# Attention loop: each pair of transposed scores issued ahead of the plain scores

**Profile.** One profiled execution on the slowest core, in us unless ns is written; L12 is line 12 of the kernel. 1 busy time (PEld: TensorE's weight loads), 2 busy tenths in 40 slices (PEclk: granted clock), 3 DMA queues, 4 the chain that ended last, 5 costly groups with the idle time before them and its releaser, 6 DMA issues.

```text
span 929.8 us, 12342 instructions
## 1 busy us (share of the span) xinstructions
PE 803.6 (86%) x4033; PEld 329.8 (35%) x4033; DVE 701.5 (75%) x1221; ACT 429.2 (46%) x582; POOL 427.4 (46%) x640
## 2 busy tenths in 40 slices
PE   3999999950999779997898898988898799979995
PEld 1555555520443343443343312111123244334442
DVE  6885839660998557789656699999995788868886
ACT  5778383750333214343121377776764344334341
POOL 0587869898111103864384875953811011111111
PEclk9999999985999999999999999998999899999999
DMA  9755543432000022000043002313522000010001
GB/s 362 220 147 155 149 124 96 123 111 85 1 1 0 1 106 98 1 1 1 5 89 44 23 22 47 66 33 41 52 24 23 1 1 1 1 45 0 0 0 45
DMA packets 49333, 54.48 MB, mean 59 GB/s; under 512 B 11660, under 2 KB 40316, under 8 KB 49276
## 3 DMA queue, kind: packets, MB, share of 16 engines
q1 hardware_dynamic: 41980, 47.86, 18.9%
q0 software_dynamic: 7296, 5.91, 3.9%
HBM read 41.02 MB, written 2.10 MB: 46 GB/s over the span
## 4 chain that ended last, share of the span: by engine, by line
PE 26%; issue 25%; POOL 22%; DVE 16%; DMA 6%; SPq 4%; ACT 2%; DVEq 0%; POOLq 0%; ACTq 0%
DVE work L1251 9%; PE ps L1474 5%; PE ps L1329 5%; POOL work L518 5%; PE ps L1330 5%; PE ps L1331 5%; PE ps L1590 3%; POOL work L494 3%; DMA work<-in_gate_w 3%; DMA work<-in_up_w 3%; POOL work L508 2%; POOL work L504 2%; POOL wf L497 2%; POOL wf L514 2%; PE ps L1563 2%
## 5 line engine op out<-in xcount | busy, mean ns | idle before, releaser
L1474 PE MATMUL ps<-work,wf 128*128 128x512 f16 x896 | 240.2, 393 | 22.5 <-DVE work L1010 9.6
L518 POOL TENSOR_TENSOR work<-work 128x512 f16<-128x512 f32 x56 | 65.0, 1160 | 316.7 <-ACT work L726 316.7
L1101 DVE SCALAR_TENSOR_TENSOR wa<-ps,work,wa 128x512 f32<-128x512 f32 x168 | 125.2, 745 | 55.8 <-PE ps L1474 50.1
L1251 DVE TENSOR_REDUCE work<-ps 128x1 f16<-128x512 f32 x256 | 159.8, 683 | 8.9 <-PE ps L1563 8.8
L767 ACT ACTIVATE wa<-ps 128x1024 f32<-128x1024 f32 x128 | 126.0, 1023 | 57.3 <-PE ps L1576 57.3
L1112 DVE SCALAR_TENSOR_TENSOR wa<-ps,work,wa 128x512 f32<-128x512 f32 x168 | 125.5, 747 | 22.5 <-PE ps L1474 16.3
L1474 PEld LDWEIGHTS ps<-work,wf 128*128 128x128 f16 x896 | 87.4, 100 | 143.1 <-issue 14.4
L717 ACT ACTIVATE wa<-ps,work 128x512 f32<-128x512 f32 x112 | 76.1, 680 | 133.7 <-PE ps L1474 133.7
L1329 PE MATMUL ps<-wa,work 128*128 128x512 f16 (+1 forms) x328 | 121.8, 371 | 4.8 <-DVE wa L851 3.6
L1329 PE MATMUL ps<-wf,work 128*128 128x512 f16 x224 | 85.6, 382 | 44.0 <-POOL work L518 43.8
L1330 PE MATMUL ps<-wa,work 128*128 128x512 f16 (+1 forms) x328 | 121.6, 371 | 0.0
(11 more groups left out here) (141 smaller groups left out, 1175.0 us busy)
## 6 DMA issues: line engine op xcount, KB each, us to landing
work<-in_gate_z SPq DMA_DIRECT2D x28, 128.0 KB, 2.9
work<-in_gate_w SPq DMA_DIRECT2D x28, 128.0 KB, 3.0
work<-in_up_z SPq DMA_DIRECT2D x28, 128.0 KB, 3.0
work<-in_up_w SPq DMA_DIRECT2D x28, 128.0 KB, 3.1
work<-in_down_z SPq DMA_DIRECT2D x28, 128.0 KB, 3.1
work<-in_down_w SPq DMA_DIRECT2D x28, 128.0 KB, 2.2
work<-in_down_s SPq DMA_DIRECT2D x28, 128.0 KB, 2.9
work<-in_qkvw SPq DMA_DIRECT2D x1, 3072.0 KB, 9.9
```

Of the source, the lines that this page charges most:

```text
L518: pool.tensor_tensor(h_t[b][1], h_f[b], h_t[b][0], ALU.subtract).then_inc(hf_lo, 1)
L1101: dve.scalar_tensor_tensor(gate_sum[n % 2], ps[:, (6, 5, 7)[g - 1], :], gate_scale(g, n), gate_sum[n % 2], ALU.mult, ALU.add).then_inc(dve ...
L1251: dve.tensor_reduce(maxima[:, p % 2, at:at + 1], ps[:, r % 3, :], AX, ALU.max).then_inc(max_done, 1)
L1474: mm = pe.matmul(ps[:, bank, :], w[:, g, ib * P:(ib + 1) * P], x_t[part][:, g, :], start=part == 0, stop=part == 1)
```

**Starting point.**

| | before |
|---|---|
| median of 3 runs | 933.74 us (929.04 to 934.32) |
| profiled execution, its own time | 931.58 us |
| its span | 929.8 us |
| TensorE busy | 803.6 us (86%) |
| VectorE busy | 701.5 us (75%) |
| ScalarE busy | 429.2 us (46%) |
| granted TensorE clock, mean | 0.963 |
| maxima, line 1251 (VectorE), 256 | 159.8 us, 683 ns each |
| exponentials, line 767 (ScalarE), 128 | 126.0 us, 1023 ns each |
| plain scores from `work`, line 1563, 224 | 70.3 us |
| transposed scores from `work`, line 1576, 224 | 59.6 us |

**Reference program.**

```python
def _L0_ffn_ref(x):                       # used twice, before and after the attention
    ...
    return jnp.dot(jax.nn.silu(jnp.dot(x, gate_proj)) * jnp.dot(x, up_proj), down_proj)

def _L0_attn_b_ref(x, attn_qkvw, attn_qkvb, attn_ow, attn_ob):
    qkv = x @ attn_qkvw + attn_qkvb
    ...                                   # q, k, v: (2, 32, 512, 16)
    scores = jnp.einsum('bhqd,bhkd->bhqk', q, k) * scale
    probs = jax.nn.softmax(scores, axis=-1)
    ctx = jnp.einsum('bhqk,bhkd->bhqd', probs, v)
    ctx = jnp.transpose(ctx, (0, 2, 1, 3)).reshape(B, S, H)
    return ctx @ attn_ow + attn_ob

x = x + _L0_attn_a_ref(_layernorm(x), ...)
x = x + _L0_ffn_ref(_layernorm(x), ...)
x = x + _L0_attn_b_ref(_layernorm(x), ...)
x = x + _L0_ffn_ref(_layernorm(x), ...)
```

**Modification.** In the first half of each round of the loop the transposed pair of step e is issued before the plain scores of step t rather than after them; in the second half the transposed pair of step e + 1 is issued before the last plain score rather than after it. The number of instructions and their waits stay the same.

```diff
             for t in range(AHEAD, STEPS + AHEAD, 2):
                 e = t - AHEAD
+                scores_t(e)
                 if t < STEPS:
                     scores(t, 0)
                     scores(t, 1)
-                scores_t(e)
-                if t < STEPS:
                     scores(t + 1, 0)
                 if e < CH:
                     qkv_unit(1, 8 + e)
...
                 if e >= CH:
                     weigh((e - 4) // 2)
+                scores_t(e + 1)
                 if t < STEPS:
                     scores(t + 1, 1)
-                scores_t(e + 1)
                 if e < CH:
                     qkv_unit(1, 8 + e + 1)
```

**Estimate beforehand.** The prediction took VectorE's maxima to bound the attention loop. Per group of eight steps, +0.5 to +0.6 minus 0.2 gave about +0.3 us, over some 14.5 groups +4 to +5 us: 938 us, range 929 to 945 us.

**Outcome.** Slower: a run takes 0.66% more time than it did.

The changed kernel took 938.54 us (median of 7 runs, 937.27 to 940.21) against 933.74 us before (7 runs, 929.04 to 935.3). The ratio is 1.0066, with a 95% interval of 1.0042 to 1.009. The medians differ by 4.8 us, and the interval allows a loss of 4 to 8 us. The profiled execution after the change has a span of 935.5 us, 5.7 us more than before.

A forecast was written before the change was run, and what follows sets the result against it.

The forecast's parts named there:

- VectorE's maxima set the pace and the plain score behind the weighting has no slack: Attention loop: four maxima take about 2.49 us; the score ends at 603.88, its maximum is due at about 603.89.
- The pair delays the score by 0.15 to 0.2 us: Last plain score of a round: the transposed pair ahead delays it, and VectorE, 0.15 to 0.2 us in three rounds of four.
- In the round of the copy the earlier pair gives 0.2 us back: Fourth round, where the weighting waits for ScalarE's copy: exponential, copy and weighting come some 0.2 us sooner.
- The sum for each group of eight steps: Attention loop: +0.5 to +0.6 minus 0.2, about +0.3 us a group; over some 14.5 groups +4 to +5 us.
- The pair at the head of the round costs nothing: Pair before a round's first plain score: no cost while its exponentials are done in time, as ScalarE's idle time says.
- The other side: Rival: the score has more slack, earlier transposed scores end all 8.8 us of VectorE's waiting, 925 us; no separate chance given.

**Why the prediction was right.**

The forecast was 938 us, by a loss of 4 to 5 us in the attention loop; the time is 938.54 us, 4.8 us above the kernel before. The mechanism was right, the loss it brings was sized too small, and that the time came so near is in part luck. The main cause is that in each round of the loop (two steps) the last plain score, the matmul behind the weighting that feeds VectorE's next maximum, had no slack, and the transposed pair put ahead of it delays its start by 0.22 us; VectorE, which sets the pace, stands idle that long in three rounds of four. With only this half of the change made, the kernel took 939.42 us, and with the pair split, so that its matmul on the score's own rows comes behind the score, 932.0 us against 932.49 for the kernel before.

- *VectorE's maxima set the pace and the plain score behind the weighting has no slack*: right. Before, four maxima took 2.49 us a round without a gap; after, a round takes 2.71 us, the whole delay of 0.22 us. The pace has passed to a ring through both engines: maximum, plain score, weighting, transposed pair, plain score.
- *The pair delays the score by 0.15 to 0.2 us*: a little small, and read off a gap with another cause. The forecast took the delay from the 0.21 us between the pair's two starts, but that gap was the upper half waiting for the plain score on its rows. With the pair in front, its halves lie on different rows and take 0.39 us together, the time of one (seen with the second half of the change alone), and the plain score follows the half on its own rows by one full matmul, 0.22 us.
- *In the round of the copy the earlier pair gives 0.2 us back*: right. VectorE's wait there fell from 0.58 to 0.38 us. With the pair moved in one round of four only, the one that feeds this copy, VectorE waited 0.38 us in a group and the kernel took 929.3 us, though some of that gain goes with a shorter time at TensorE's low clock (1.2 GHz; 3.5 us of the loop in place of 6.8).
- *The sum for each group of eight steps, about +0.3 us over some 14.5 groups*: the term for a group was too small. A group grew from 10.76 to 11.22 us, by 0.455 us on average (three times 0.22 less 0.20). Eleven groups between transposes of the maxima grew so, and the opening rounds added 0.68 us. The other two groups (628.65 to 654.32 us of the kernel before) hold VectorE's four reciprocals and the stretch in which TensorE's granted clock fell to 0.50; they took 25.67 us before and 25.12 after, 0.55 us less. So 11 x 0.455 + 0.68 - 0.55 is 5.1 us, which is what the loop grew by, from 154.63 to 159.76 us. With the second half of the change alone the low clock lasted as long as before, and the loop grew by 6.2 us, as 13.7 such groups would. So the number of groups was about right.
- *What made the time come out so near*: luck, in two parts. In the profiled executions the changed kernel spent about 3.4 us of the loop at the low clock in place of 6.8, a difference that the forecast didn't have and that is worth about 1 us as an estimate (the second half alone, with 6.8 us, had a loop 1.1 us longer). And the 933.74 us before, from which the forecast started, stand above the 932.49 us of 21 later runs of the same kernel, against which the loss is 6 us.
- *The pair at the head of the round costs nothing*: right. With that half alone the kernel took 932.81 us against 932.49.
- *The other side, all of VectorE's waiting ended by earlier transposed scores, 925 us*: it didn't come. The earlier pair shortened that wait by 0.20 of 0.58 us in a group and didn't end it; exponential, copy and weighting still follow one another.

What stays open is why the low clock lasts 3.4 us in some kernels and 6.8 us in others, and how it falls in the executions without a profile. VectorE's longest wait goes with it: 1.31 us before and 1.74 us with the second half alone, against 0.49 us with the full change. No run isolated it. The other 0.6 us of the 5.7 us between the two profiled spans lie outside the loop, where the order of work is the same.

**What to carry to other kernels.**

Before moving an instruction ahead of another in a queue that an in-order engine shares, find the consumer that sets the pace and compare when its input arrives with when it is due: here they were some 0.01 us apart, so one matmul of delay, 0.22 us, went into VectorE's wait in full. Here matmuls on different rows of TensorE started 0.01 us apart and those on the same rows 0.22 us, so what counted was which rows stood ahead, not how many instructions. A move that gains in one round of four and loses in the other three is best made in that one round: 929.3 us in place of 938.54. And before a difference of a few us is put down to one cause, look at the granted clock of the stretch in both profiles.

**What was unexpected of the hardware.**

A matmul of 49 rows and one of 48 on the other half of the rows started 0.01 us apart, though they carry different weights, and one on the same half followed 0.22 us behind. That this order alone, with the same instructions and waits, and the same time at the low clock in the loop, is the difference between 938.54 and 932.0 us was sharper than forecast.
